# Two small stages in one block, side by side in a double bank, in an adapter and expert kernel

**Trace summary.** One profiled execution on the slowest core, in us unless ns is written; L12 is line 12 of the kernel. 1 busy time (PEld: TensorE's weight loads), 2 busy tenths in 40 slices (PEclk: granted clock), 3 DMA queues, 4 the chain that ended last, 5 costly groups with the idle time before them and its releaser, 6 DMA issues.

```text
span 653.2 us, 15009 instructions
## 1 busy us (share of the span) xinstructions
PE 632.1 (97%) x5770; PEld 403.8 (62%) x5770; DVE 534.4 (82%) x1070; ACT 555.5 (85%) x570; POOL 400.5 (61%) x389
## 2 busy tenths in 40 slices
PE   7679999899999999999999999999999999999998
PEld 5456565566666666666666666666666666665565
DVE  2878897798989888898988989898888989978444
ACT  1567987799888888988888988889898898999994
POOL 2137665575666667666666766666675766566573
PEclk9899999999999999999999999999999999999999
DMA  7676896979869595985949689595967759394940
GB/s 204 204 174 159 211 219 137 228 192 219 201 147 232 133 224 149 212 209 136 226 140 224 164 197 215 131 221 149 220 178 173 164 136 220 92 224 108 225 84 33
DMA packets 40465, 116.22 MB, mean 178 GB/s; under 512 B 6090, under 2 KB 27210, under 8 KB 36170
## 3 DMA queue, kind: packets, MB, share of 16 engines
q1 hardware_dynamic: 40010, 115.00, 74.3%
q10 hardware_dynamic: 384, 0.26, 0.2%
HBM read 100.30 MB, written 14.42 MB: 176 GB/s over the span
## 4 chain that ended last, share of the span: by engine, by line
PE 86%; DMA 4%; DVE 4%; SPq 4%; ACT 2%; issue 1%; DVEq 0%; ACTq 0%
PE psum L940 35%; PE psum L949 34%; PE psum L900 5%; PE psum L868 4%; PE psum L882 2%; PE psum L846 2%; PE psum L837 2%; DMA wb<-route_scratch 2%; ACT hid L550 2%; SPq L294 1%; PE psum L859 1%; DMA hid<-in_w 1%; DMA route_scratch<-routeT 1%; SPq L291 1%; DVE wout L740 1%; PE psum L905 1%
## 5 line engine op out<-in xcount | busy, mean ns | idle before, releaser
L550 ACT ACTIVATE hid<-psum,b_s 128x1024 f32<-128x1024 f32 x512 | 531.2, 1121 | 63.3 <-PE psum L940 63.3
L450 POOL TENSOR_TENSOR total<-total,wout 128x512 f32<-128x512 f32 x190 | 247.5, 1303 | 148.3 <-DVE wout L740 134.7
L940 PE MATMUL psum<-parts,w_s 128*128 128x512 f32 x1024 | 285.8, 418 | 8.0 <-DVE wout L740 7.5
L740 DVE SCALAR_TENSOR_TENSOR wout<-psum,b_s,wb 128x256 f32<-128x256 f32 x512 | 220.7, 478 | 75.5 <-PE psum L949 69.8
L949 PE MATMUL psum<-hid,w_s 128*32 128x256 f32 x4096 | 247.6, 382 | 0.1
L940 PEld LDWEIGHTS psum<-parts,w_s 128*128 128x128 f32 x1024 | 183.9, 188 | 64.3 <-ACT hid L550 17.1
L949 PEld LDWEIGHTS psum<-hid,w_s 128*32 128x32 f32 x4096 | 120.0, 109 | 113.0 <-ACT hid L550 45.1
L445 POOL TENSOR_TENSOR total<-wout 128x512 f32<-128x512 f32 x32 | 41.3, 1292 | 46.8 <-DVE wout L740 46.7
L432 POOL TENSOR_TENSOR lo<-hT,hi 128x256 fp32r<-128x256 f32 x32 | 23.6, 756 | 29.4 <-ACT hi L512 25.7
L868 PE MATMUL psum<-ynT,wm_s 128*128 128x256 f32 x128 | 35.7, 404 | 0.0
L900 PE MATMUL psum<-wo_s,mixT 128*128 128x256 f32 x120 | 33.9, 405 | 0.0
(11 more groups left out here) (64 smaller groups left out, 411.8 us busy)
## 6 DMA issues: line engine op xcount, KB each, us to landing
wb<-route_scratch SPq DMA_DIRECT2D x116, 512.0 KB, 8.7
parts<-parts_scratch SPq DMA_DIRECT2D x62, 256.0 KB, 6.3
xT<-in_xt SPq DMA_DIRECT2D x16, 256.0 KB, 12.6
pf<-in_prof SPq DMA_DIRECT2D x16, 256.0 KB, 11.3
xin<-in_x SPq DMA_DIRECT2D x16, 256.0 KB, 12.3
parts_scratch<-hi SPq DMA_DIRECT2D x31, 128.0 KB
parts_scratch<-lo SPq DMA_DIRECT2D x31, 128.0 KB
out_rows<-fin SPq DMA_DIRECT2D x15, 256.0 KB, 5.8
```

The costliest lines, as they stand in the source:

```text
L450: nc.gpsimd.tensor_tensor(total[:], total[:], wout[:, g, h * HALF:(h + 1) * HALF], ALU.add).then_inc(summed, 1)
L550: nc.scalar.activation(hid[k % 2][:, j], hidden_banks(n), ACT.Gelu, bias=b1_s[:, e:e + 1]).then_inc(gelu_done, 1)
L740: last = nc.vector.scalar_tensor_tensor(out=wout[:, g, at:at + TOK], in0=expert_bank(k, h)[:, j * TOK:(j + 1) * TOK], scalar=b2_s[:, e:e + 1],
L940: last = nc.tensor.matmul(hidden_banks(n)[:, cols], w1_s[:, e], parts[c][:, cols], start=True, stop=True)
```

**Starting point.**

| | before |
|---|---|
| median of 3 runs | 658.72 us |
| the profiled execution's own time | 654.99 us |
| its span in the profile | 653.2 us |
| TensorE (PE) busy | 632.1 us, 97% |
| ScalarE (ACT) busy | 555.5 us, 85% |
| VectorE (DVE) busy | 534.4 us, 82% |
| GpSimd (POOL) busy | 400.5 us, 61% |
| mean granted TensorE clock | 0.997 of full speed |
| chain that ended last | PE 86% |

**Computes.**

```python
z = relu(x @ Wd[id] + bd); y = x + z @ Wu[id] + bu         # stages down, up
n = (y - mean) * rsqrt(var + eps) * g + b                  # turn (transposes it)
h = n @ Wm + bm                                            # heads0, heads1: 128 features each
t = h.reshape(-1, 32); w = softmax(t @ expert_emb)         # logits
topw, topi = top_k(w, 2)                                   # route
hmid = gelu(t @ W1 + b1); eo = hmid @ W2 + b2              # hidden, gelu, experts: all 16 experts
out = (eo[topi] * topw).sum().reshape(...) @ Wo + bo       # weight, sum, project0/1: 128 tokens each
return x + out
```

**Patch.** Both halves of the heads are run in the second block of a sample, both halves of the projection in the third; the halves lie in the two banks of one double bank, so that the pair is one use of the rotation. The fifth and eighth blocks hold no small stage. The stages of the first eight blocks stay as they were.

```diff
-    if p == SAMPLES - 1 and g in (5, 7):
-        return ("project1", p - 1) if g == 5 else (None, None)
-    name, s = (("turn", p + 2), ("heads0", p + 2), ("heads1", p + 2), ("logits", p + 2),
-               ("project0", p - 1), ("down", p + 3), ("up", p + 3), ("project1", p - 1))[g]
+    name, s = (("turn", p + 2), ("heads", p + 2), ("project", p - 1), ("logits", p + 2),
+               (None, -1), ("down", p + 3), ("up", p + 3), (None, -1))[g]
...
+    def small_beside(key):
+        twin = (key[0][:-1] + "0", key[1])
+        i = where[twin]
+        where[key], before[key] = i, []
+        holder[i].append(key)
...
         for key in small_stages(k):
-            small(next(uses) % 4, key)
+            if k >= BLOCKS and key[0] in ("heads1", "project1"):
+                small_beside(key)
+            else:
+                small(next(uses) % 4, key)
...
+        def half_bank(name, s):
+            key = (name, s)
+            return psum[:, 2 * where[key] + (1 if key in beside else 0)]
...
-                    if g == 2 and 1 <= p < SAMPLES:
+                    if g == 1 and 1 <= p < SAMPLES:
                         bias_residual(p - 1)
...
+                    if name == "heads":
+                        keep_heads(s, 0)
+                        keep_heads(s, 1)
...
-                    if name in ("project0", "project1"):
-                        finish(s, int(name[-1]))
+                    if name == "project":
+                        finish(s, 0)
+                        finish(s, 1)
```

More of the change, by code:

```diff
@@ L73, in small_stages @@
     name, s = stage(k // BLOCKS, k % BLOCKS)
-    return ([(name, s)] if name else []) + ([("down", 3)] if k == 3 else [])
+    halves = [(name + "0", s), (name + "1", s)] if name in ("heads", "project") else [(name, s)] if name else []
+    return halves + ([("down", 3)] if k == 3 else [])
 def turned_in(k):
@@ L85, in ring_order @@
 def ring_order():
-    where, before, filled, drained = {}, {}, {}, {}
+    where, before, filled, drained, beside = {}, {}, {}, {}, set()
     holder, fills, drains = [[] for _ in range(4)], [0] * 4, [0] * 4
@@ L98, in ring_order @@
         small(i, (name, s))
+    def small_beside(key):
[3 more added lines that the diff above has]
+        holder[i].append(key)
+        fills[i] += 1
+        drains[i] += DRAINS[key[0]]
+        filled[key], drained[key] = fills[i], drains[i]
+        beside.add(key)
     uses = itertools.count()
@@ L125, in ring_order @@
                 large(key)
-    return where, before, filled, drained
+    return where, before, filled, drained, beside
 def build(nc, x, xt, ids, prof, wm, bm, emb, w1, b1, w2, b2, wo, bo, ident, rank, out):
@@ L236, in build @@
         route_turned, route_kept = sem("route_turned"), sem("route_kept")
-        where, before, filled, drained = ring_order()
+        where, before, filled, drained, beside = ring_order()
         last_project = [psum[:, 2 * where[("last", 0)] + t, 0:D] for t in range(T2)]
@@ L618, in keep_heads @@
                     at_least(dve, lo_ready, 2 * (s - 1))
-                nc.vector.tensor_scalar(hT[s % 2][:, o], single[b][:, 0:TOK], bm_s[:, o:o + 1], None, ALU.add).then_inc(small_drained[b], 1)
+                nc.vector.tensor_scalar(hT[s % 2][:, o], half_bank(f"heads{o}", s)[:, 0:TOK], bm_s[:, o:o + 1], None, ALU.add).then_inc(small_drained[b], 1)
             def logit_differences(s):
@@ L749, in finish @@
                     at_least(dve, out_stored, 16 * (s - 1))
-                nc.vector.tensor_tensor(fin[s % 2][:, t], single[b][:, 0:D], xin[s % XRING][:, t], ALU.add).then_inc(small_drained[b], 1)
+                nc.vector.tensor_tensor(fin[s % 2][:, t], half_bank(f"project{t}", s)[:, 0:D], xin[s % XRING][:, t], ALU.add).then_inc(small_drained[b], 1)
             def finish_last():
@@ L867, in heads @@
                 for c in range(CC):
-                    last = nc.tensor.matmul(single[b][:, 0:TOK], wm_s[:, c, o * P:(o + 1) * P], ynT[:, c],
+                    last = nc.tensor.matmul(half_bank(f"heads{o}", s)[:, 0:TOK], wm_s[:, c, o * P:(o + 1) * P], ynT[:, c],
                                             start=(c == 0), stop=(c == CC - 1))
@@ L899, in project @@
                 for c in range(CC):
-                    last = nc.tensor.matmul(single[b][:, 0:D], mixT[s % 2][:, c, t * P:(t + 1) * P], wo_s[:, c],
+                    last = nc.tensor.matmul(half_bank(f"project{t}", s)[:, 0:D], mixT[s % 2][:, c, t * P:(t + 1) * P], wo_s[:, c],
                                             start=(c == 0), stop=(c == CC - 1))
```

**Predicted.** The prediction took TensorE to bound the kernel where the change acts. Losses of 0.3 us (eighth block) and 0.4 us (fifth), about 0.7 us per sample over 13 samples, less vanished waits, made 8.3 us: 667 us, range 661 to 675.

**Effect.** New time over old: 1.0048, so close to no change.

The changed kernel has a median of 661.44 us (659.77 to 663.79, 21 runs) against 658.09 us for the kernel before (655.64 to 661.73, 21 runs taken beside them): a ratio of 1.0048, 95% interval 1.0034 to 1.0061. It is slower by 0.5%, 3.35 us.

What follows compares the result with a forecast made beforehand.

Steps and rivals of the forecast that it cites:

- TensorE's chain has no gap, so nothing can be gained but the little that it now waits: On TensorE, mid-run: no matmul is added or removed, so only its few present waits could be won.
- The emptied blocks run at ScalarE's pace, and more so where the tanh sits: Fifth and eighth blocks: gelus set the pace, 4.03 us per block in the eighth; the tanh between gelus delays the fifth more.
- The longer blocks give nothing back: Blocks holding both halves: no time is regained, as ScalarE cannot work on tiles not yet made.
- Two blocks 1.06 us longer and two 1.06 us shorter, 3.71 us: Per sample on TensorE: two blocks gain a 1.06 us small stage, the fifth and eighth lose one and last 3.71 us.
- the two losses: TensorE's forecast waits per sample: 0.3 us for the emptied eighth block, about 0.4 us for the fifth.
- Over 13 samples: Whole run: the loss of about 0.7 us per sample was counted for 13 samples, giving 9 us.
- the term of 0.7 us per sample: Fifth and eighth blocks together: about 0.7 us lost in each sample to waits for gelus.
- the 8.3 us: Whole kernel: forecast total loss, 9 us over 13 samples less a little for earlier waits that vanish.
- The likeliest case: Whole kernel: slower by over 1%, given a chance of 0.70.
- The rival that the prediction named: Emptied blocks: the banks' slack hides most, each losing under 0.2 us, kernel near 662 us; no chance of its own given.

**Why the prediction had the direction and the mechanism right and the size wrong.**

**The main cause.** The changed kernel is 0.5% slower (661.44 against 658.09 us, ratio 1.0048) because in the two blocks without a small stage TensorE gains on ScalarE, and the hidden group that follows (the eight matmuls that fill the next block's four hidden tiles) waits for a gelu to free the bank of its third tile: 0.22 us after the fifth block of a sample and 0.11 us after the eighth, 0.33 us together, against a sample that grew from 38.47 to 38.79 us. With one gelu in each of these blocks cut by half the changed kernel took 658.17 us, level with the kernel before (ratio 0.9995, 0.9977 to 1.0014), and a sample took 38.47 us again; the same cut on the kernel before left it at 657.51 us (ratio 0.9991). In the trace the weight load of the third tile stands idle until a gelu ends behind both emptied blocks, and no longer does with the cut. The loss is thus shown to be ScalarE's pace in the emptied blocks.

**"TensorE's chain has no gap, so nothing can be gained but the little that it now waits": the lengths hid waits.** The matmuls are the same, and no version tried was measurably faster than the kernel before. But the kernel before already waited for ScalarE in every sample: its hidden group took 2.05 us behind the turn and 2.10 us behind the logits, with a weight load held up by a gelu in both, against 1.87 us behind the route's transposes, where no load waits.

```profile
312.81 2.05 PE psum L940 x8
...
337.37 1.87 PE psum L940 x8
```

That is about 0.4 us of a sample of 38.47 us, an estimate from these lengths. The changed kernel still has both waits (2.06 and 2.09 us), so the change neither won nor lost them, and no run tried to win them.

**"The emptied blocks run at ScalarE's pace, and more so where the tanh sits": right.** With the tanh alone moved out of the fifth block the kernel took 659.35 us (ratio 1.0015, 0.9999 to 1.0031), a sample 38.55 us instead of 38.79, and the hidden group after that block fell from 2.28 to 2.06 us.

**"The longer blocks give nothing back": right for ScalarE, wrong for TensorE.** ScalarE stands idle for 1.72 and 1.52 us after the two blocks that hold a pair of halves. But on TensorE the pair takes 1.93 us where its halves took twice 1.06 us, which the prediction did not see.

**"Two blocks 1.06 us longer and two 1.06 us shorter, 3.71 us": the step that failed.** The 1.06 us of a small stage was read as its own cost. It holds 0.19 us that every block pays once, for whatever comes behind the expert matmuls. A second half behind the first adds 0.87 us (1.93 for the pair), and a block without a small stage has a floor of 2.06 us for the hidden group + 1.86 us for the experts = 3.92 us, not 3.71 or 3.73. With all four gelus of the emptied blocks cut by half, so that ScalarE had 1.31 us to spare, the hidden group still took 2.06 us and the kernel 657.75 us (ratio 1.0001). Measured from 3.71 us, the two losses were forecast as 0.3 and 0.4 us, and the chain of waits does show 0.30 and 0.41 us; but 0.19 us of each comes back in the pairs. From the true floor they are 0.11 and 0.22 us. The row that should have warned stood in the profile before: in its last samples the hidden group took 2.16 us where ScalarE set the pace, and 2.06 us in a block without a small stage where no gelu held it up (571.38 us).

```profile
569.52 1.86 PE psum L949 x32
571.38 2.06 PE psum L940 x8
```

**"Over 13 samples": a little too many.** From the turn stage at 158.36 us to the one at 543.02 us the kernel before needs 384.66 us for ten samples, the changed one 388.02 us (159.61 to 547.63): 3.36 us. In the two samples ahead of that the change costs nothing, 80.54 us against 81.31, since there routing weights still on their way by DMA set the time: TensorE waits 2.4 us for VectorE's weighting in both kernels (in the kernel before, VectorE itself waits 2.89 us for that transfer), and in the kernel before another 1.50 us earlier on, which is gone after. These are the waits in the timelines, of TensorE and VectorE in the kernel before and then of TensorE in the changed one:

```profile
104.63 1.20 PE L940 MATMUL psum<-parts,w_s 128*128 128x512 f32 x4 [1.50 <-DVE wout L740]
...
126.12 1.19 PE L940 MATMUL psum<-parts,w_s 128*128 128x512 f32 x4 [2.37 <-DVE wout L740]
124.41 1.66 DVE L740 SCALAR_TENSOR_TENSOR wout<-psum,b_s,wb 128x256 f32<-128x256 f32 x4 [2.89 <-DMA wb<-route_scratch]
```

```profile
127.56 1.58 PE L961 MATMUL psum<-parts,w_s 128*128 128x512 f32 x4 [2.36 <-DVE wout L757]
```

The tail behind the last turn stage is 0.5 us longer (110.7 against 110.2 us to the end of the span). The sum, 3.36 - 0.77 + 0.5 = 3.1 us, is close to the measured 3.35 us. So the term of 0.7 us per sample should have been 0.33, and the 8.3 us came out as 3.35.

**The time and the range.** 667 us was forecast, 661 to 675 as the range; 661.44 us lies at its lower edge, and not by the sum's working. The likeliest case was "slower by over 1%", and the measured one is 0.5%. The rival that the prediction named, each emptied block losing under 0.2 us and the kernel near 662 us, comes closest to what happened, though by way of the 0.19 us that the pairs give back and not by slack in the banks.

**What to carry to other kernels.**

Read the cost of a short stage on the busiest engine as a difference between two stretches of the trace that hold it and do not, next to the same neighbours, and not as the length of its row: part of the row can be a price that the next piece of work pays when the stage is gone. Spreading small work evenly over a loop pays when a second engine needs nearly the whole block (here four gelus in a row take 4.13 us of a block of 1.87 + 1.86 + 1.06 = 4.79 us): a long block leaves that engine idle, a short one makes it late, and the four double banks did not bridge it in full: of each block made 0.87 us shorter, 0.11 or 0.22 us were lost again. A row of matmuls that is longer than its twins elsewhere can hold a wait although the engine counts as busy; the weight loads of the same matmuls name what they waited for. Before emptying a block, move the second engine's extra work out of it too.

**What the runs showed of the hardware.**

Going from the 32-column expert matmuls to a run of 128x128 weights costs about 0.19 us once: four passes of the heads take 1.06 us and eight take 1.93 us, so four more add 0.87, and a hidden group takes 2.06 us right behind the experts and 1.87 us behind heads, projection, up or the route's transposes, at a fully granted clock. No run isolated what the 0.19 us is; one weight load of 128 columns is 0.19 us long in the trace, which would fit a load that cannot hide behind the short matmuls ahead of it, but this is only argued.

A wait for a bank need not show ahead of the first matmul that writes it. In the third tile of the hidden group behind the eighth block of the changed kernel (weight load at 311.69 us) the first matmul starts 0.23 us after the one ahead of it, as in a group without waits, but the second starts 0.34 us after the first, where a tile without a wait has 0.23 us; this is the whole 0.11 us lost there. The Trainium skill, "TensorE: Matmul & The Clock Gate", section "Back-to-back issue gap", says that the spacing in a stream of weight loads and matmuls is set by both. The trace agrees: the matmuls of that tile are the same as in the others, only its loads came later, and the spacing grew from 0.23 to 0.34 us.
